# A selective-scan loop with fp32 spreads of delta, and its preparations one per pair behind a scan

### What is the reference?

```python
def step(h, inp):
    dt, bt, ct, ut = inp
    h = jnp.exp(dt[..., None] * A) * h + (dt * ut)[..., None] * bt[:, None, :]
    return (h, jnp.einsum('bdn,bn->bd', h, ct))
...
dts = jnp.einsum('kbrl,kdr->kbdl', dt_stack, dt_w)
delta = jax.nn.softplus(dts + dt_b[:, None, :, None])
ys = jax.vmap(_selective_scan)(xs, delta, A, Bst, Cst, Ds)
```

### Which lines change?

The three bf16 parts are gone: `part`, `first_rests` and the tile `res` are removed, and each spread is one fp32 matmul, delta of pair i first, then the input of pair i + 1. The 0/1 matrix becomes an fp32 tile of its own with its own load. The preparations of directions 2 and 3 are parted into single instructions and placed behind different scans; those of direction 1 up to `log1p` stand ahead of the loop. The zeroing of the first columns is done in two steps, and ScalarE takes the exp of pair 0 before the last direction's Abs, Exp and Relu.

```diff
+BOUNDED_AT = {4: 2, 11: 3}
+LOST_AT = {7: 2, 14: 3}
+LOG_AT = {7: 2, 14: 3}
+LOG1P_AT = {8: 2, 15: 3}
+SMALL_LOG_AT = {0: 1, 8: 2, 15: 3}
+DELTA_LOG_AT = {1: 1, 9: 2, 16: 3}
+DELTA_AT = {2: 1, 10: 2, 17: 3}
+DELTA_U_AT = {12: 2, 19: 3}
...
@@ gpsimd
             lost(pool, 0)
+            lost(pool, 1)
+            log1p(pool, 1)
...
-                if i in (1, 5, 6):
-                    lost(pool, {1: 1, 5: 2, 6: 3}[i])
-                if i in (2, 7, 8):
-                    log1p(pool, {2: 1, 7: 2, 8: 3}[i])
-                if i in (9, 13):
-                    delta_u(pool, {9: 2, 13: 3}[i])
-                if i in (4, 10, 18):
-                    part(pool, {4: 1, 10: 2, 18: 3}[i], 0)
-                if i in (5, 11, 19):
-                    part(pool, {5: 1, 11: 2, 19: 3}[i], 1)
+                if i in LOST_AT:
+                    lost(pool, LOST_AT[i])
+                if i in LOG1P_AT:
+                    log1p(pool, LOG1P_AT[i])
+                if i in DELTA_U_AT:
+                    delta_u(pool, DELTA_U_AT[i])
...
@@ scalar
             for k in range(DIRS):
...
+                if k == 2:
+                    decays(0)
             bc_copy(1)
+            log_of(1)
             act.wait_ge(half_c1_set, 1)
-            for i in range(PAIRS):
+            square(1)
+            act.activation(grid(u[:, 3]), columns_first(u[:, 1]), ACT.Copy).then_inc(u_back_ready, 1)
+            for i in range(1, PAIRS):
...
-                if i in (1, 4, 5):
-                    log_of({1: 1, 4: 2, 5: 3}[i])
-                    square({1: 1, 4: 2, 5: 3}[i])
+                decays(i)
+                if i in LOG_AT:
+                    log_of(LOG_AT[i])
+                    square(LOG_AT[i])
...
@@ tensor
-                for part in range(PARTS):
-                    spread_part(i, 0, part)
-                    if i + 1 < PAIRS:
-                        spread_part(i + 1, 1, part)
+                spread_delta(i)
+                if i + 1 < PAIRS:
+                    spread_input(i + 1)
...
+            def spread_delta(i):
+                for s, (g, m) in enumerate(pair_tiles[i]):
+                    rows_ = slice(32 * g, 32 * g + 32)
+                    src = dd[rows_, i // PAIRS_PER_DIR, 0].rearrange("p (b l) -> p b l", b=2)[:, :, 1:SEQ]
+                    dst = decay_banks(i)[:, s].rearrange("p (b l) -> p b l", b=2)[:, :, 1:SEQ]
+                    pe.matmul(dst, spread[rows_, m], src, start=True, stop=True).then_inc(dspread, 1)
+
+            def spread_input(i):
+                for s, (g, m) in enumerate(pair_tiles[i]):
+                    rows_ = slice(32 * g, 32 * g + 32)
+                    last = pe.matmul(bank(4 + s), spread[rows_, m], dd[rows_, i // PAIRS_PER_DIR, 1], start=True, stop=True)
+                last.then_inc(uspread, 1)
...
@@ vector
             bounded(0)
             small_log(0)
+            dve.wait_ge(relu_ready, 2)
+            zero_first_columns(0)
             log1p(dve, 0)
+            delta_log(0)
             delta(0)
-            dve.wait_ge(relu_ready, DIRS)
-            dve.memset(ps[:, 0:4, :].rearrange("p s (b l) -> p (s b) l", l=SEQ)[:, :, 0:1], 0.0).then_inc(first_cols_zero, 1)
...
-            first_rests(0)
             delta_u(dve, 0)
-            dve.wait_ge(*u_made(0))
-            first_rests(1)
+            bounded(1)
...
-                if i in (0, 3, 4):
-                    bounded({0: 1, 3: 2, 4: 3}[i])
-                if i in (2, 5, 6):
-                    small_log({2: 1, 5: 2, 6: 3}[i])
-                if i in (3, 8, 9):
-                    delta({3: 1, 8: 2, 9: 3}[i])
+                if i in BOUNDED_AT:
+                    bounded_from(BOUNDED_AT[i])
+                if i - 1 in BOUNDED_AT:
+                    bounded_to(BOUNDED_AT[i - 1])
+                if i - 2 in BOUNDED_AT:
+                    bounded_one(BOUNDED_AT[i - 2])
+                if i in SMALL_LOG_AT:
+                    small_log(SMALL_LOG_AT[i])
+                if i in DELTA_LOG_AT:
+                    delta_log(DELTA_LOG_AT[i])
+                if i in DELTA_AT:
+                    delta(DELTA_AT[i])
                 if i == 3:
                     delta_u(dve, 1)
```

More of the change, by code:

```diff
@@ L127, in build @@
         ident16, tri16, ones16 = k16("ident"), k16("tri"), k16("ones")
-        spread = k16("spread").rearrange("p (m c) -> p m c", c=P)
         spread_w = {8: k16("spread_w8").rearrange("p (m c) -> p m c", c=P),
@@ L188, in build @@
         dd = view(2560, 4096).rearrange("p (k v l) -> p k v l", k=DIRS, v=2)
-        res = view(6656, 4096).rearrange("p (b r v l) -> p b r v l", b=2, r=2, v=2)
+        spread = view(6656, PER_GROUP * P).rearrange("p (m c) -> p m c", c=P)
         bc = view(18944, 4096).rearrange("p (k v l) -> p k v l", k=DIRS, v=2)
@@ L254, in build @@
         rev_ps, u_ready, dts_ps, delta_ready = sem("rev_ps"), sem("u_ready"), sem("dts_ps"), sem("delta_ready")
-        delta_u_ready, rest_ready = [sem("delta_u_dve"), sem("delta_u_pool")], sem("rest_ready")
+        delta_u_ready = [sem("delta_u_dve"), sem("delta_u_pool")]
         abs_ready, z_ready, log_ready, z1_ready = sem("abs_ready"), sem("z_ready"), sem("log_ready"), sem("z1_ready")
@@ L261, in build @@
         first_cols_zero, bias_half = sem("first_cols_zero"), sem("bias_half")
-        rest0_ready = [sem("delta_rest"), sem("delta_u_rest")]
         dspread, uspread, exp_done = sem("dspread"), sem("uspread"), sem("exp_done")
@@ L333, in log1p @@
             eng.tensor_tensor(z1[k], z1[k], dd[:, k, 1], ALU.add).then_inc(log1p_ready[on], 1)
[L335 to L346, removed]
         pair_tiles = [[(2 * (i % 2) + s, (i % PAIRS_PER_DIR) // 2) for s in range(2)] for i in range(PAIRS)]
@@ L364, in _ @@
             get("w_bc", w_bc[:], d["w_bc"])
+            get("spread", view(6656, PER_GROUP * P), d["spread"])
             get("c16", c16[:], d["c16"])
@@ L493, in square, with decays @@
                 act.activation(z_[k], zmin[k], ACT.Square, bias=half_c1[:]).then_inc(square_ready, 1)
+            def decays(i):
+                k = i // PAIRS_PER_DIR
+                if i == 0:
+                    act.wait_ge(aneg_ready, 1)
+                for s, (g, m) in enumerate(pair_tiles[i]):
+                    act.wait_ge(dspread, 2 * i + s + 1)
+                    q = 16 * k + PER_GROUP * g + m
+                    a = decay_banks(i)[:, s].rearrange("p (b l) -> p b l", b=2)[:, :, 1:SEQ]
+                    act.activation(a, a, ACT.Exp, scale=aneg[:, q:q + 1]).then_inc(exp_done, 1)
             for k in range(DIRS):
@@ L502, in _ @@
                     log_of(0)
-                if k == 2:
-                    act.wait_ge(rev_ps, 1)
-                    act.activation(u[:, 1], bank(5), ACT.Copy).then_inc(u_back_ready, 1)
                 if k == 1:
@@ L511, in _ @@
                     act.activation(aneg[:], aexp[:], ACT.Copy, scale=-1.0).then_inc(aneg_ready, 1)
+                    act.wait_ge(rev_ps, 1)
+                    act.activation(u[:, 1], bank(5), ACT.Copy).then_inc(u_back_ready, 1)
+                if k == 2:
+                    decays(0)
             bc_copy(1)
+            log_of(1)
             act.wait_ge(half_c1_set, 1)
-            for i in range(PAIRS):
+            square(1)
+            act.activation(grid(u[:, 3]), columns_first(u[:, 1]), ACT.Copy).then_inc(u_back_ready, 1)
+            for i in range(1, PAIRS):
                 k, ii = divmod(i, PAIRS_PER_DIR)
[L517 to L525, removed]
-                if i in (1, 4, 5):
-                    log_of({1: 1, 4: 2, 5: 3}[i])
-                    square({1: 1, 4: 2, 5: 3}[i])
+                decays(i)
+                if i in LOG_AT:
+                    log_of(LOG_AT[i])
+                    square(LOG_AT[i])
                 if k < DIRS - 1 and ii in (3, 5):
@@ L718, in bias_blocks, with delta_known @@
                     last.then_inc(bias_seen, 1)
[L721 to L729, removed]
+            def delta_known(i, v):
+                k, first = divmod(i, PAIRS_PER_DIR)
+                if first == 0 and v == 0:
+                    pe.wait_ge(delta_ready, k + 1)
+                elif first == 0:
+                    pe.wait_ge(*u_made(k))
@@ L754, in spread_first @@
-            def spread_first(v):
-                split_known(0, v)
-                for part in range(PARTS):
-                    spread_part(0, v, part)
+                    src = dd[rows_, i // PAIRS_PER_DIR, 0].rearrange("p (b l) -> p b l", b=2)[:, :, 1:SEQ]
[6 more added lines that the diff above has]
+                last.then_inc(uspread, 1)
@@ L760, in spread_ahead @@
             def spread_ahead(i):
-                split_known(i, 0)
+                delta_known(i, 0)
                 if i + 1 < PAIRS:
-                    split_known(i + 1, 1)
+                    delta_known(i + 1, 1)
                     pe.wait_ge(mul_done, i + 1)
-                if i >= 2:
+                if i == 1:
```

(64 more changed lines are left out.)

### Where does the old version spend its time?

One profiled execution on the slowest core, in us unless ns is written; L12 is line 12 of the kernel. 1 busy time (PEld: TensorE's weight loads), 2 busy tenths in 40 slices (PEclk: granted clock), 3 DMA queues, 4 the chain that ended last, 5 costly groups with the idle time before them and its releaser, 6 DMA issues.

```text
span 377.5 us, 4373 instructions
## 1 busy us (share of the span) xinstructions
PE 289.8 (77%) x1582; PEld 127.5 (34%) x1582; DVE 248.8 (66%) x471; ACT 146.8 (39%) x285; POOL 129.1 (34%) x78
## 2 busy tenths in 40 slices
PE   6996451435374657958679989998999999987996
PEld 3332010100011112501333468886324652443332
DVE  2227699969999999898642567453325441556785
ACT  1157333313143243235026548552563026503452
POOL 3000155488579798576900005321001010010000
PEclk9699558556689796578969999999899999999999
DMA  8960000000000000000400000000000000000000
GB/s 253 360 235 0 2 0 1 0 0 2 0 1 0 3 0 2 0 2 1 167 0 2 0 0 3 3 0 0 2 0 3 0 0 2 0 0 2 2 0 14
DMA packets 4983, 9.97 MB, mean 26 GB/s; under 512 B 2673, under 2 KB 3249, under 8 KB 4706
## 3 DMA queue, kind: packets, MB, share of 16 engines
q1 hardware_dynamic: 4962, 9.70, 7.4%
HBM read 9.57 MB, written 0.13 MB: 26 GB/s over the span
## 4 chain that ended last, share of the span: by engine, by line
PE 45%; DVE 16%; POOL 10%; issue 7%; ACT 3%; DVEq 0%; POOLq 0%
PE ps L856 8%; POOL arena L421 6%; PE ps L836 6%; DVE arena L1164 6%; PE ps L628 4%; PE ps L967 4%; DVE arena L1154 2%; PE ps L841 2%; PE ps L955 2%; PE ps L738 2%; POOL bias L438 2%; PE ps L875 2%; PE ps L780 1%; PE ps L941 1%; PE ps L822 1%
## 5 line engine op out<-in xcount | busy, mean ns | idle before, releaser
L421 POOL TENSOR_TENSOR arena<-arena 128x1024 f32<-128x1024 f32 x31 | 74.1, 2394 | 51.3 <-DVE arena L1164 51.2
L738 PE MATMUL ps<-arena,c 32*128 32x512 bf16 (+1 forms) x384 | 40.6, 509 | 63.0 <-DVE arena L1154 52.6
L1164 DVE TENSOR_TENSOR_SCAN arena<-ps,arena 128x1024 f32<-128x1024 f32 x32 | 72.9, 2280 | 0.2
L523 ACT ACTIVATE ps<-ps,aneg 128x510 f32<-128x510 f32 x64 | 39.6, 656 | 84.8 <-PE ps L738 84.8
L397 POOL TENSOR_TENSOR rstd<-ve,mhalf 128x4 f32<-128x4 f32 (+1 forms) x8 | 8.7, 1088 | 113.0 <-DVE ve L1059 112.3
L1154 DVE TENSOR_TENSOR arena<-ps,arena 128x1024 f32<-128x1024 f32 x32 | 38.6, 1206 | 8.0 <-PE ps L738 4.4
L738 PEld LDWEIGHTS ps<-arena,c 32*128 32x128 bf16 x384 | 9.0, 105 | 102.5 <-DVE arena L1154 70.7
L628 PE MATMUL ps<-idle 128*128 128x512 bf16 x155 | 37.3, 395 | 1.3 <-POOL idle L400 1.3
L780 PE MATMUL ps<-arena,c 128*32 128x512 f32 x128 | 26.4, 859 | 1.0 <-POOL arena L421 0.8
L856 PE MATMUL ps<-arena 128*64 128x512 f32 x96 | 25.6, 611 | 0.1
L466 ACT ACTIVATE xt<-ps 64x256 f32<-64x256 f32 (+1 forms) x8 | 3.0, 381 | 57.6 <-PE ps L637 57.6
(11 more groups left out here) (215 smaller groups left out, 499.7 us busy)
## 6 DMA issues: line engine op xcount, KB each, us to landing
arena<-in_w SPq DMA_DIRECT2D x5, 512.0 KB, 5.6
bias<-in_rpb SPq DMA_DIRECT2D x1, 1408.0 KB, 9.1
w<-in_w SPq DMA_DIRECT2D x2, 512.0 KB, 7.1
arena<-in_w SPq DMA_DIRECT2D x1, 1024.0 KB, 10.7
c<-in_c SPq DMA_DIRECT2D x1, 740.0 KB, 5.1
c<-in_c SPq DMA_DIRECT2D x1, 608.0 KB, 6.8
arena<-in_w_conv SPq DMA_DIRECT2D x1, 576.0 KB, 4.2
w_bc<-in_w_bc SPq DMA_DIRECT2D x1, 512.0 KB, 5.7
```

The lines of the kernel that those rows point to most:

```text
L421: pool.tensor_tensor(hc[:, i % HC_SLOTS], states[i % 4], c_all, ALU.mult).then_inc(hc_done, 1)
L523: act.activation(a, a, ACT.Exp, scale=aneg[:, q:q + 1]).then_inc(exp_done, 1)
L738: done.append(pe.matmul(dst, spread[rows_, m], src, start=(part == 0), stop=(part == PARTS - 1)))
L1164: dve.tensor_tensor_scan(h, decay_banks(i).rearrange("p s l -> p (s l)"), h, 0.0, ALU.mult, ALU.add).then_inc(scan_done, 1)
```

### How long did it take before?

| what | value |
|---|---|
| the profiled execution's own time, and its span | 379.33 us, 377.5 us |
| busy over the span: TensorE (PE), VectorE (DVE), ScalarE (ACT), GpSimd (POOL) | 289.8, 248.8, 146.8, 129.1 us |
| from 45 to 159 us (114 us, inside the scan loop): PE, DVE, ACT, POOL busy | 61.6, 108.6, 39.1, 83.6 us |
| granted TensorE clock there (share of full speed) | 0.69 |
| 32 scans (L1164), mean | 2.28 us |
| 32 `times_b` (L1154), mean | 1.21 us |
| scans of pairs 0 to 9 start at | 43.20, 49.68, 52.99, 57.33, 66.01, 74.18, 78.21, 85.71, 89.03, 97.29 us |
| behind the scan of pair 9: L1121, L1123 | 0.72, 2.71 us |
| behind the scan of pair 3: L1098, L1099, L1101, L1121, L1123, L318 | 0.40, 2.57, 0.41, 0.74, 0.69, 0.69 us |

### What did the forecast say?

VectorE was taken to bound the scan loop. 18 us saved in the loop plus 4 us from an earlier first scan, less 2 us for the fp32 spreads, gave about 20 us saved and 361 us, range 354 to 371.

### Did it help?

New time over old: 0.942, so faster.

The changed kernel takes 358.79 us (median of 11 runs, 354.67 to 360.98), the kernel before 378.80 us (10 runs). The ratio of comparable executions is 0.942, with a 95% interval of 0.937 to 0.947: faster by 5.8%, or 22 us. Executions of one kernel differ by some 5 us here, and the time goes with the mean clock granted to TensorE (354.67 us at 0.906, 359.01 us at 0.890, both of the changed kernel); ratios therefore leave out the most disturbed ones. The profiled execution took 359.01 us, its span is 357.2 us.

What follows compares the result with a forecast made beforehand.

Steps and rivals of the forecast that it cites:

- The loop: Scan loop to the scan after pair 9: preparations and stalls fall from 27.6 to about 9.5 us, gaining 18 us.
- The wait ahead of pair 8: VectorE's 3.44 us stall ahead of pair 8's input, waiting for GpSimd's bf16 parts, goes away.
- The start: Ahead of the loop: delta spread at about 32.5 us, first scan near 39 instead of 43.20, 4 us gained.
- The fp32 spreads: On TensorE, four replace twelve bf16 ones: 1.9 us at half clock, 2 us of loss taken in all.
- The chain: Spreads of 1.9 us plus exps of 1.24 just fit the 3.32 us period; every second pair slips 0.2 to 0.5.
- The way to the other side: TensorE's fp32 spreads run one after another, bounding pairs at nearly 5 us: about 415 us; slower by over 2%, 0.07.

### Why was the prediction right?

**The main cause.** VectorE's preparations of delta had been waiting for GpSimd. In the kernel before, seven preparations, most of them the second or third behind a scan, came up beside GpSimd's product with C or another GpSimd instruction and took 1.6 to 2.8 us instead of 0.4 to 0.75: some 13 us above their price in all. With one preparation per pair, directly behind the scan, it starts 0.2 us ahead of that product. With the old places put back and the fp32 spreads kept, the scan loop took 132.5 us instead of 117.9, nearly all of the 133.5 of before, and the kernel was 15 us slower by the ratios (0.981 and 0.942). With the bf16 parts kept and only placing and start changed, the loop took 118.9 us and the kernel 365.05 us. So placing gives about 14.5 of the 15.5 us saved in the loop, and by the ratios 13 to 15 of the 22 us. It includes three preparations of 0.4 us that now stand ahead of the loop, and, where the parts are kept, their earlier place on GpSimd.

**It is the place within the pair, not the number per pair.** With one preparation per pair moved behind the following product with B, all else the same, the kernel took 380.4 us and the preparations 1.7 to 2.2 us. That GpSimd is what they wait for was shown from the other side too: with GpSimd's product in the kernel before cut to an eighth for six pairs, a preparation beside it fell from 2.57 to 0.68 us, while one beside another GpSimd instruction stayed at 2.11. The Trainium skill, "SBUF — State Buffer", section "Who interferes with whom", states this as an exclusive lock: a VectorE instruction with two SBUF inputs or in a 2-port mode and a GpSimd instruction that reads SBUF block each other, and the one that issues first goes first; one with at most one SBUF input outside these modes doesn't contend. The traces agree: the scans took 2.28 us and the products with B 1.2 us in every kernel, whatever GpSimd did. The `TENSOR_SCALAR` preparations read one tile from SBUF and did wait; they took 0.40 us for 512 columns where the ones with two inputs took 0.67 to 0.75, which would fit such a mode, but no run tested it.

**The loop, forecast 18 us less 2.** The forecast took away the 27.6 us of preparations and waits up to pair 9 and left 9.5 us for the preparations, less 2 us of loss by the fp32 spreads. The sixteen preparations of the changed kernel did cost 9.5 us. Two of them, behind the scans of pairs 8 and 15, took 1.0 us directly behind a scan, as GpSimd was still at its own share of the softplus. The loop's excess over its bare periods went from 29.4 to 13.8 us, so the net was 15.5 us where 16 had been forecast.

**The wait ahead of pair 8, forecast to go.** It went. VectorE had waited 3.44 us for TensorE's spreads of the input, and these for the second bf16 part of direction 1, made late on GpSimd. In the timelines of GpSimd and TensorE of the kernel before:

```profile
80.43 2.39 POOL L345 TENSOR_TENSOR arena<-arena 128x1024 f32<-128x1024 f32 x1
82.88 1.47 PE L738 MATMUL ps<-arena,c 32*128 32x510 bf16 x12 [5.24 <-POOL arena L345]
```

Parts that came still later cost 7.7 us at one place when the bf16 parts were put back behind pairs 13 and 14, and nothing of that size behind pairs 11 and 12.

**The start, forecast 4 us earlier.** The first scan began 3.7 us earlier (39.54 instead of 43.20). Counted from VectorE's first preparation of direction 0, so that differences ahead of it fall out, the way to it fell from 16.9 to 12.6 us. With the bf16 parts kept it took 14.8 us in two kernels, so about 2.1 us is the four remainders on VectorE, and 2.1 us the reordering.

**The fp32 spreads, forecast 1.9 us at half clock and 2 us of loss in all.** Four took 2.08 us at half clock and 1.13 at full clock, against 1.46 and 0.86 for the twelve bf16 ones. Waits for TensorE late in the loop were 4.3 us; 1.8 us of such excess stood there before, so the loss is 2.5 us. The chain was cut finer than forecast: 2.08 us and 1.24 us for the exps are 3.32 us, all of the period, and the longest wait, 2.2 us, came where products of the first experts' biases stood between the spreads, which the forecast had not named. Between the profiled executions, fp32 instead of bf16 parts in time is worth 2.9 us net: 1.0 us in the loop, where shorter preparations (2.9 us) outweigh the longer waits (1.9 us), and 1.8 ahead of it.

**The way to the other side** was that the fp32 spreads would not run beside each other on their row groups, at about 415 us. They did: the spreads of delta and of the input start 0.01 us apart, and all four were done in one matmul's time, 2.08 us, as long as a single fp32 matmul of 512 columns took at half clock in the same loop. The Trainium skill, "TensorE: Matmul & The Clock Gate", section "The mechanism" of Part 3, describes that matmuls in distinct row groups run concurrently; the trace agrees, for fp32 too.

The measured 358.8 us lies 2 us below the 361 that were forecast. The medians differ by 20.0 us, just the forecast saving; the 2 us come from the start of the sum, which took the kernel before at 381.4 us (two runs), where ten runs give 378.8. That the saving comes out to a tenth is luck, as executions of one kernel differ by 5 us. By the ratio the saving is 22 us, and between the profiled executions 20.3 us.

### What carries over to other kernels?

When the same VectorE instruction takes 0.4 us in one place and 2.6 us in another, look for a GpSimd instruction that spans the difference; its wait hides in busy time, and no view of waits names it. If GpSimd is idle and its work starts at a VectorE instruction's end, one short instruction fits ahead of it for its own price (0.41 us here), and a second one pays for the rest of GpSimd's instruction (2.57 us). If GpSimd is still at something else, as at a bf16 part when the parts were kept, the first one waits too (1.1 us instead of 0.4). Put one there per period, and give what GpSimd must deliver (here the parts) enough periods ahead of its reader.

### What did the runs show beside that?

- The wait has another side, which costs nothing here. Behind a preparation of 0.67 us GpSimd's product took 2.7 us (at 49.91 and 53.83 us of the changed kernel), behind one of 0.41 us 2.38, and with none 2.35. Where the product was all that GpSimd had to do in a period, it had 0.9 to 1.3 us to spare.
- Fewer TensorE instructions did not slow the clock in the loop: it was granted 0.75 with fp32 spreads (84.8 us busy in 117.9) and 0.72 with bf16 parts in time (75.1 us busy in 118.9). At half clock the fp32 chain has no slack left beside the sums and the bias products, at full clock it has; this would fit the spread of the changed kernel's executions (354.67 us at 0.906, 359 at 0.89), but no trace of the faster ones exists, so this is argued and not shown.
